# Centring the key projection by a mean made on TensorE, loads by partition halves, and new engine orders

**Profile.** One profiled execution on the slowest core, in us unless ns is written; L12 is line 12 of the kernel. 1 busy time (PEld: TensorE's weight loads), 2 busy tenths in 40 slices (PEclk: granted clock), 3 DMA queues, 4 the chain that ended last, 5 costly groups with the idle time before them and its releaser, 6 DMA issues.

```text
span 103.6 us, 1890 instructions
## 1 busy us (share of the span) xinstructions
PE 97.7 (94%) x620; PEld 86.4 (83%) x620; DVE 74.6 (72%) x194; ACT 49.8 (48%) x107; POOL 33.6 (32%) x60
## 2 busy tenths in 40 slices
PE   6999999989999999999999999999999999999930
PEld 6999896979997789887888888999988888899920
DVE  0455598999999989996841899999923014798980
ACT  0516997336288970177316932643204163721630
POOL 5005329539881069670600007005000040000540
PEclk9999999999999999999999999999999999999997
DMA  2999999900000000000000000000200002400066
GB/s 33 276 366 427 403 399 387 331 32 0 9 0 3 0 0 0 0 0 6 0 0 0 0 0 0 3 0 6 101 0 0 0 0 82 171 6 28 23 206 199
DMA packets 5465, 9.06 MB, mean 87 GB/s; under 512 B 464, under 2 KB 3408, under 8 KB 5456
## 3 DMA queue, kind: packets, MB, share of 16 engines
q1 hardware_dynamic: 4448, 6.77, 18.3%
q10 hardware_dynamic: 1008, 2.18, 5.9%
HBM read 6.85 MB, written 2.10 MB: 86 GB/s over the span
## 4 chain that ended last, share of the span: by engine, by line
PE 71%; DMA 10%; DVE 9%; SPq 2%; POOL 2%; issue 1%; ACT 1%; DVEq 0%; POOLq 0%; ACTq 0%
PE p_ring L1068 33%; PE p_ring L1120 11%; DMA XX<-xx 10%; PE p_ring L1147 9%; PE p_ring L1129 5%; PE p_slab L1046 4%; PE p_scores L993 2%; PE p_slab L1035 1%; PE p_slab L1036 1%; DVE X L782 1%; DVE st L679 1%; PE p_slab L1171 1%; PE p_scores L1171 1%; DVE st L617 1%; PE p_probsT L1011 1%
## 5 line engine op out<-in xcount | busy, mean ns | idle before, releaser
L457 ACT ACTIVATE gate<-p_ring,bias 128x512 f32<-128x512 f32 x24 | 16.4, 691 | 27.7 <-PE p_ring L1129 21.0
L1068 PE MATMUL p_ring<-HT_hi,W_lo 128*128 128x512 f32 (+1 forms) x56 | 15.7, 364 | 0.0
L1068 PE MATMUL p_ring<-HT_hi,W_hi 128*128 128x512 f32 (+1 forms) x56 | 15.7, 369 | 0.0
L1068 PE MATMUL p_ring<-HT_lo,W_hi 128*128 128x512 f32 (+1 forms) x56 | 14.8, 363 | 0.0
L1068 PEld LDWEIGHTS p_ring<-HT_hi,W_lo 128*128 128x128 f32 x56 | 9.8, 188 | 1.7
L1068 PEld LDWEIGHTS p_ring<-HT_lo,W_hi 128*128 128x128 f32 x56 | 9.6, 188 | 1.4
L1068 PEld LDWEIGHTS p_ring<-HT_hi,W_hi 128*128 128x128 f32 x56 | 9.1, 189 | 1.3 <-issue 0.2
L717 DVE SCALAR_TENSOR_TENSOR add<-gate 128x512 f32<-128x512 f32 x8 | 5.5, 687 | 5.4 <-ACT gate L457 5.4
L340 POOL TENSOR_TENSOR U_lo<-U,U_hi 128x256 fp32r<-128x256 f32 x8 | 6.2, 803 | 9.4 <-ACT U_hi L487 6.2
L737 DVE SCALAR_TENSOR_TENSOR C_lo<-C,C_hi 128x512 fp32r<-128x512 f32 x8 | 5.4, 683 | 4.2 <-ACT C_hi L466 4.2
L360 POOL TENSOR_TENSOR XX<-head,XX 128x512 f32<-128x512 f32 x2 | 2.6, 1296 | 17.8 <-ACT head L472 17.8
(11 more groups left out here) (146 smaller groups left out, 228.1 us busy)
## 6 DMA issues: line engine op xcount, KB each, us to landing
X<-x SPq DMA_DIRECT2D x2, 512.0 KB, 10.2
XX<-xT SPq DMA_DIRECT2D x2, 512.0 KB, 6.9
out<-XX SPq DMA_DIRECT2D x3, 256.0 KB, 2.2
out<-X SPq DMA_DIRECT2D x3, 256.0 KB, 2.2
XX<-xx ACTq DMA_DIRECT2D x2, 256.0 KB, 6.4
XX<-xx SPq DMA_DIRECT2D x2, 256.0 KB, 6.1
XX<-xx SPq DMA_DIRECT2D x1, 512.0 KB, 10.3
XX<-xx ACTq DMA_DIRECT2D x1, 512.0 KB, 10.4
```

The costliest lines, as they stand in the source:

```text
L457: nc.scalar.activation(gate[:, q, oc], p_ring[n % RING][:], ACT.Tanh, bias=bias[:, c:c + 1], scale=1.0 if q == 2 else 0.5).then_inc(s_act, 1)
L1068: last = mm(bank[:, half(h)], w[:, k, q, oc * P:(oc + 1) * P], ht[:, STEPS * g + t, k, half(h)], start=(start and k == 0), stop=(stop and ...
```

**Old kernel.**

| what | value |
|---|---|
| median of 3 runs | 104.99 us (104.83 to 105.17) |
| the profiled execution's own time | 105.29 us |
| its span in the trace | 103.6 us |
| PE busy | 97.7 us (94%) |
| DVE busy | 74.6 us (72%) |
| ACT busy | 49.8 us (48%) |
| POOL busy | 33.6 us (32%) |

**Reference program.**

```
def layernorm(x): return (x - mean(x)) / sqrt(var(x) + 1e-5)

T    = ctx @ W.T + b                          # (2, 77, 256)
att  = softmax(layernorm(x) @ T.T)            # (2, 1024, 77)
x    = x + relu(att @ ctx @ W.T + b)          # = relu(att @ T), rows of att sum to 1
n    = layernorm(x)
c    = in_c
for t in (0, 1):
    f = sigmoid(n[t] @ wf.T + c @ uf.T + bf)
    i = sigmoid(n[t] @ wi.T + c @ ui.T + bi)
    g = tanh   (n[t] @ wc.T + c @ uc.T + bc)
    c = f * c + i * g
out  = x + tanh(n @ wo.T + c @ uo.T + bo)
```

**Modification.** Three things are changed together. (1) The centred weights and bias are gone. PE makes the mean over the features of `T` in one more bank, from the bias and from the row means of the weights that DVE has anyway; ACT copies it to `T_mean`, and DVE computes `Tc_T = T + b - T_mean` from the banks that `T_T` is read from, so that `T_T` is copied after `Tc_T`. (2) Each of the two queues now loads one half of the partitions of slabs 0 and 1, rows and transposed input together, instead of one kind or one half of the tiles for all partitions. (3) The orders of all four compute engines are redone; the start is shown here, and the rest holds the same calls in another order. The first run of filling matmuls has 28 instead of 35.

```diff
 # sync queue (the scalar queue loads [HALF:] in the same way)
-                sp.dma_start(XX[:, 0, h, 0], xx[:, 0, h, 0]).then_inc(l_x[0, h], 16)
+                sp.dma_start(XX[0:HALF, 0, h], xx[0:HALF, 0, h]).then_inc(l_x[0, h], 16)
...
-            sp.dma_start(XX[:, 1, 0], xx[:, 1, 0]).then_inc(l_x[1, 0], 16)
+            sp.dma_start(XX[0:HALF, 1], xx[0:HALF, 1]).then_inc(l_x[1, 0], 16)
 # scalar
-            def tc_copy(oc):
-
-                act.wait_ge(s_tcps, oc + 1)
-                act.wait_ge(s_bc, 1)
-                nc.scalar.add(Tc_T[:, oc], p_tc[oc][:, 0:STEPS * KEYS], b_c[:, oc:oc + 1]).then_inc(s_tc, 1)
+            def t_mean():
+
+                act.wait_ge(s_tmps, 1)
+                nc.scalar.copy(T_mean[:], p_tmean[:, 0:STEPS * KEYS]).then_inc(s_tmean, 1)
             def t_copy(oc):
 
-                act.wait_ge(s_tps, KC)
+                act.wait_ge(s_tc, oc + 1)
...
+            t_mean()
+            t_copy(0)
             t_copy(1)
-            t_copy(0)
-            tc_copy(1)
-            t_rows_copy()
             u_hi(0)
             exponentials(0, 0)
+            t_rows_copy()
+            exponentials(0, 1)
+            probs_T_copy(0, 0, 2)
             t_hi()
-            probs_T_copy(0, 0, 2)
-            exponentials(0, 1)
+            probs_T_copy(0, 2, TILES)
             w_hi(0)
             w_hi(1)
-            probs_T_copy(0, 2, TILES)
             exponentials(1, 0)
             exponentials(1, 1)
             h_hi(0, 0)
-            w_head_hi()
+            u_hi(1)
+            probs_T_copy(1)
             h_hi(0, 1)
-            probs_T_copy(1)
 # vector
             def tc_copy(oc):
 
-                dve.wait_ge(s_tcps, oc + 1)
-                dve.wait_ge(s_bc, 1)
-                nc.vector.tensor_scalar(Tc_T[:, oc], p_tc[oc][:, 0:STEPS * KEYS], b_c[:, oc:oc + 1], None,
-                                        ALU.add).then_inc(s_tc, 1)
+                dve.wait_ge(s_tps, oc + 1)
+                dve.wait_ge(s_tmean, 1)
+                nc.vector.scalar_tensor_tensor(Tc_T[:, oc], p_t[oc][:, 0:STEPS * KEYS], vec[:, V_ATTN + oc:V_ATTN + oc + 1],
+                                               T_mean[:], ALU.add, ALU.subtract).then_inc(s_tc, 1)
...
-            w_centered(0)
-            w_centered(1)
-            bias_centered()
             stats1(0, 0)
             tc_copy(0)
+            tc_copy(1)
             stats1(0, 1)
             score_max(0, 0, 2)
             max_scaled(0, 0, 2)
             score_max(0, 2, TILES)
+            max_scaled(0, 2, TILES)
             reciprocal(0, 0, 2)
-            max_scaled(0, 2, TILES)
             normalise(0, 0, 2)
             stats1(1, 0)
-            stats1(1, 1)
-            t_lo()
             reciprocal(0, 2, TILES)
             normalise(0, 2, TILES)
+            stats1(1, 1)
             score_max(1)
+            t_lo()
+            residual(0, 0)
             max_scaled(1)
-            residual(0, 0)
+            residual(0, 1)
             stats2(0, 0)
-            residual(0, 1)
+            stats2(0, 1)
             reciprocal(1)
-            stats2(0, 1)
 # tensor
+            def keys_mean(k):
+
+                pe.wait_ge(l_cw[k], 16)
+                pe.wait_ge(s_wmean, k + 1)
+                last = mm(p_tmean[:, 0:STEPS * KEYS], w_mean[:, k, 0:1].to_broadcast([P, P]), CW[:, k, D:],
+                          start=False, stop=(k == KC - 1))
+                if k == KC - 1:
+                    last.then_inc(s_tmps, 1)
...
-            keep_warm(35, p_ring[0])
+            keep_warm(28, p_ring[0])
+            bias_mean()
+            keys_mean(0)
             t_transposed(CW, 0, p_t, s_tps)
-            keep_warm(1, p_ring[0])
-            bias_mean()
+            keys_mean(1)
             t_transposed(CW, 1, p_t, s_tps)
-            tc_transposed(0)
-            tc_transposed(1)
-            fill(3, p_rows, s_bc, 1)
+            keep_warm(8, p_ring[0])
+            fill(3, p_rows)
+            scores(0, 0, 2)
+            scores(0, 2, TILES)
             t_rows()
-            scores(0, 0, 2)
-            fill(2, p_uc0, s_bc, 1)
-            scores(0, 2, TILES)
             u_c0(0, 0)
-            fill(1, p_rows, s_trc, 1)
+            fill(2, p_rows, s_trc)
             u_c0(0, 1)
-            u_c0(0, 2)
             probs_turn(0, 0, 2)
             scores(1)
+            probs_turn(0, 2, TILES)
             attend(0, 0)
-            probs_turn(0, 2, TILES)
+            attend(0, 1)
+            u_c0(0, 2)
             u_c0(1, 0)
-            attend(0, 1)
```

More of the change, by code:

```diff
@@ L24 @@
 WIDE = 80
+HALF = P // 2
 AGAIN = P - KEYS
@@ L65, in build @@
         w_mean = sb("w_mean", [P, KC, 2])
-        W_c = sb("W_c", [P, KC, D])
-        b_c = sb("b_c", [P, KC])
+        T_mean = sb("T_mean", [P, STEPS * KEYS])
         T_rows = sb("T_rows", [P, STEPS, D])
@@ L119, in build @@
         p_t = (p_probsT, p_ring[3])
-        p_tc = (p_slab[0], p_slab[1])
+        p_tmean = p_slab[0]
         p_rows = p_ring[2]
-        p_bmean = p_ring[1]
         p_uc0 = p_ring[1]
@@ L167, in build @@
         l_cw = [sem(f"l_cw{k}") for k in range(KC)]
-        l_x = {(s, h): sem(f"l_x{s}_{h}") for s, h in ((0, 0), (0, 1), (1, 0), (1, 1), (2, 0), (3, 0))}
-        l_xT = {n: sem(f"l_xT{n}") for n in ("0_0", "0_1", 2, 3)}
+        l_x = {(s, h): sem(f"l_x{s}_{h}") for s, h in ((0, 0), (0, 1), (1, 0), (2, 0), (3, 0))}
+        l_xT = {n: sem(f"l_xT{n}") for n in (2, 3)}
         stored = [sem(f"stored{j}") for j in range(TILES)]
@@ L186, in build @@
         s_wmean = sem("s_wmean")
-        s_bmean = sem("s_bmean")
-        s_bc = sem("s_bc")
+        s_tmps = sem("s_tmps")
+        s_tmean = sem("s_tmean")
         s_tps = sem("s_tps")
         s_tT = sem("s_tT")
-        s_wc = sem("s_wc")
-        s_tcps = sem("s_tcps")
         s_trows = sem("s_trows")
@@ L372, in _ @@
             w_lo(0, 0)
-            t_mixed()
+            w_lo(0, 1)
             deviation2(0, 0)
             deviation2(0, 1)
-            w_head_lo(0)
-            w_lo(0, 1)
+            u_lo(1, 0)
+            t_mixed()
             w_lo(0, 2)
@@ L384, in _ @@
             deviation2(1, 1)
-            u_lo(1, 0)
+            deviation1(3)
+            w_head_lo(0)
+            w_head_lo(1)
             u_lo(0, 1)
@@ L391, in _ @@
             deviation2(2, 1)
-            deviation1(3)
-            w_head_lo(1)
             u_head_lo(0)
-            u_head_lo(1)
             deviation2(3, 0)
             deviation2(3, 1)
+            u_head_lo(1)
             output(0, 0)
@@ L408, in _ @@
             for h in range(2):
-                act.dma_start(XX[:, 0, h, 1], xx[:, 0, h, 1]).then_inc(l_xT[f"0_{h}"], 16)
+                act.dma_start(XX[HALF:, 0, h], xx[HALF:, 0, h]).then_inc(l_x[0, h], 16)
             act.dma_start(U[:, 1, 0:GATES], uT[:, 1, 0:GATES]).then_inc(l_u[1], 16)
-            act.dma_start(XX[:, 1, 1], xx[:, 1, 1]).then_inc(l_x[1, 1], 16)
+            act.dma_start(XX[HALF:, 1], xx[HALF:, 1]).then_inc(l_x[1, 0], 16)
             act.dma_start(W[:, 1, 0:GATES], wT[:, 1, 0:GATES]).then_inc(l_w[1], 16)
@@ L548, in _ @@
             gate_tanh(0, 0, 2)
+            gate_tanh(0, 0, 3)
             exponentials(2, 0)
             exponentials(2, 1)
-            gate_tanh(0, 0, 3)
             h_hi(1, 0)
@@ L554, in _ @@
             gate_tanh(0, 0, 4)
+            w_head_hi()
+            gate_tanh(0, 0, 5)
             probs_T_copy(2)
-            gate_tanh(0, 0, 5)
             probs_hi_again(2)
-            u_hi(1)
             c_hi(0, 0, 0)
@@ L561, in _ @@
             gate_tanh(0, 1, 0)
+            gate_tanh(0, 1, 1)
             h_hi(2, 0)
-            gate_tanh(0, 1, 1)
             gate_tanh(0, 1, 2)
@@ L566, in _ @@
             exponentials(3, 0)
+            u_head_hi()
             exponentials(3, 1)
-            u_head_hi()
+            probs_T_copy(3)
+            probs_hi_again(3)
             gate_tanh(0, 1, 3)
@@ L572, in _ @@
             gate_tanh(0, 1, 5)
-            probs_T_copy(3)
-            probs_hi_again(3)
             gate_tanh(1, 0, 0)
@@ L580, in _ @@
             gate_tanh(1, 0, 4)
+            h_hi(3, 0)
+            head_tanh(0, 0)
+            h_hi(3, 1)
+            gate_tanh(1, 0, 5)
             c_hi(1, 0, 0)
[L582 to L585, removed]
             c_hi(1, 0, 1)
+            head_tanh(0, 1)
             gate_tanh(1, 1, 0)
-            head_tanh(0, 1)
+            head_tanh(0, 2)
             gate_tanh(1, 1, 1)
-            head_tanh(0, 2)
             gate_tanh(1, 1, 2)
             gate_tanh(1, 1, 3)
-            head_tanh(0, TILES - 1, 0)
             gate_tanh(1, 1, 4)
             c_hi(1, 1, 0)
+            head_tanh(0, TILES - 1, 0)
             gate_tanh(1, 1, 5)
@@ L613, in stats1 @@
             def stats1(s, h):
-                dve.wait_ge(l_x[s, h if s < STEPS else 0], 16)
+                dve.wait_ge(l_x[s, h if s == 0 else 0], 32 if s < STEPS else 16)
                 for j in (2 * h, 2 * h + 1):
```

(233 more changed lines are left out.)

**Estimate beforehand.** PE was taken to bound the kernel from about 23 us on, its work unchanged; a dense stretch starting about 0.3 us earlier with the same DVE tail gave 104.99 - 0.3 = 104.7 us, between 103.9 and 105.6.

**Outcome.** New time over old: 1.112, so slower.

| what | before | after |
|---|---|---|
| median | 104.91 us (104.69 to 105.17, 4 runs) | 117.65 us (116.12 to 118.56, 4 runs) |
| the profiled execution's own time | 105.29 us | 117.28 us |
| span in the trace | 103.6 us | 115.5 us |
| mean granted TensorE clock | 0.994 | 0.89 |

The change makes the kernel slower: the ratio to before is 1.112, 95% interval 1.102 to 1.123. The ratio is taken from undisturbed runs, the medians from all four.

What follows compares the result with a forecast made beforehand.

Steps and rivals of the forecast that it cites:

- the load moves as many bytes as before: Load of slab 1: unchanged in bytes, so it lands near 12.9 us and slab 1 starts only then.
- at full clock: PE from about 23 us on: busy for all of the 23.00 and 25.00 us stretches read, work unchanged.
- The gain that was forecast: Dense PE stretch from about 23 us on: starts about 0.3 us earlier, with a tail of the same DVE work.
- indeed complete 0.3 us earlier: Key projection Tc_T, complete at 8.85 us before: expected some 0.3 to 0.5 us less.
- 0.2 to 0.3 us sooner: Transposes of H, made from 20.77 us on before: H comes some 0.2 to 0.3 us sooner.
- the 17.4 to 18.0 that was forecast: Exponentials of slab 1, from 17.45 us before: start between 17.4 and 18.0 us after the change.
- the gain would end in the wait for slab 1: Start of the kernel: most of the 0.3 to 0.5 us gained on Tc_T ends in a wait for DMA.
- can only open gaps: PE's work from about 23 us on: the new orders can only open gaps in it; no size given.
- The other side: Exponentials of slab 1, behind both weight casts on ACT, start 0.5 us late, delaying slab 2's scores and all PE: 105.5 us.

**Why the prediction was wrong.**

The forecast was 104.7 us, between 103.9 and 105.6; the kernel took 117.65.

**The main cause: loading by partition halves.** With slabs 0 and 1 loaded over all partitions again and nothing else changed, the kernel took 106.40 us; the kernel before with only its loads put into halves took 115.17. The step that failed was "the load moves as many bytes as before", from which slab 1 was put near 12.9 us. The bytes are the same, the rate is not: between 10 and 13 us the full DMA engines moved 254 GB/s instead of 414, and slab 1's statistics started at 16.73 us instead of 12.96. With even partitions on one queue and odd ones on the other, equal in bytes, packets and queues, it was 403 GB/s and 106.23 us. So here the range that each load spans decided, and two loads that together cover all partitions did not make up for it. The Trainium skill says so in "SBUF — State Buffer", section "Door 1: The DMA port swizzle": partitions 0 to 63 reach only 8 of the 16 ports, and its section on issuing two DMAs to hit both halves measured only 6% more for two at once. The trace agrees in kind, with 254 against 414 GB/s; which port served which packet no run here shows.

**The larger part of the price: TensorE's clock.** The prediction took PE's work as unchanged "at full clock"; the lost clock stood in its sum at nothing. It never asked what a late load does to the clock of an engine that has nothing else to do. PE was idle for 1.9 us on the key projection, complete at 9.31 us because its vector instructions stand behind row statistics that wait for slab 0 (the first scores started at 9.45 us), and for 2.1 us on the second half of `U` (until 14.10). The granted clock fell from 2.4 to 1.2 GHz at about 11.6 us and was full again only between 35 and 36 us, after the gate matmuls had begun at 33.64. In between every chain that passes through PE took about twice as long on it: the scores of slab 2 took 3.53 us instead of 1.98. With filling matmuls across both idle stretches, and the loads still slow, the clock stayed full and the kernel took 108.98 us; with the second stretch alone filled, the profiled execution lost the clock and had it back before 15 us, and the kernel took 108.58; with the first alone filled, it took 117.30. So what cost was the wait for `U` with no filling work in it. "TensorE: Matmul & The Clock Gate" in the Trainium skill, section "What's actually happening", has the throttled clock as the default that activity releases. The trace agrees in part: the full clock came back behind eighteen filling matmuls in a row, or behind the first gate matmuls, but not in the some 20 us before them in which PE was shown busy without a break.

**The sum.** By medians: 117.65 - 108.98 = 8.7 us for the clock, 108.98 - 106.40 = 2.6 us for late data at full clock, and 106.40 - 104.91 = 1.5 us for the centring and the orders. By the ratios to the kernel before (1.112, 1.033 and 1.016) it is 8.3, 1.7 and 1.7 us. The parts are good to about a microsecond, since the landing of slab 1 moved between 15.5 and 17.3 us from kernel to kernel.

**The gain that was forecast.** A start of the dense stretch 0.3 us earlier did not come even with whole loads. The key projection was then indeed complete 0.3 us earlier (8.51 us instead of 8.85) and the first scores started 0.5 us sooner (8.65 instead of 9.16), and slab 1 arrived as before. But the rows of the first transposes were made from 20.76 us against 20.77, not 0.2 to 0.3 us sooner, and the first gate matmuls started at 23.14 us against 23.10. The inverse deviations of slab 1 ran at 15.87 to 17.32 us instead of ending at 16.71, and the exponentials of slab 1 started at 18.07 us, outside the 17.4 to 18.0 that was forecast, and the scores of slab 2 at 19.91 instead of 19.30. That the gain would end in the wait for slab 1 was right; the 0.3 us that were to be left of it behind that wait were not there.

**The orders.** The prediction also said that the new orders "can only open gaps" in PE's work, and gaps there were. With whole loads PE lost about 0.5 us between 46 and 48 us waiting for the normalised rows of slab 2: POOL now makes the low parts of six weight blocks (38.05 to 42.7 us) ahead of that slab's inverse deviations, and finished these at 44.45 and 47.06 us, where the kernel before had them at 42.73 and 44.27. PE's last matmul ended at 100.05 us instead of 99.22, and the tail behind it was the same 4.4 us. The rest of the 1.5 us is not placed, and the centring was not run apart from the orders.

**The other side.** The worst case named was 105.5 us, by exponentials of slab 1 that come 0.5 us late behind the weight casts on ScalarE. With whole loads they did come 0.6 us late, but the wait that ended last was for their bias from VectorE, and the gate matmuls were not later for it. That case reasoned about orders; the danger was in the one part of the change taken as neutral.

**What to carry to other kernels.**

Let every load that is on the path span the whole partition range. Splitting a tile over the queues by kind, by tiles or by interleaved partitions kept the rate here; splitting it by lower and upper half gave 254 instead of 414 GB/s on equally busy DMA engines. Where inputs arrive late, give TensorE filling work in a free bank across each long wait: 18 filling matmuls, ahead of data that was late anyway, were worth 8 to 9 us. When a change moves any load, look at what PE does while it waits and what runs behind it: here a lost clock came back only behind those 18 matmuls or at the gate matmuls.

**What the runs showed of the hardware that was not expected.**

- The DMA engines' busy share did not tell a slow load: between 6 and 9 us and between 10 and 13 us it was 0.99 to 1.05 in all eight kernels, at rates from 253 to 414 GB/s.
- A load by halves can also hold up what stands behind it. The second half of `U`, loaded over all partitions and queued behind slab 0 on ScalarE's queue, landed 11.2 us after its issue in the kernel after and 8.4 in the kernel before; the first half, on SyncE's queue, took 8.2 us in both. The row of the kernel after stands first:

```profile
U<-uT ACTq DMA_DIRECT2D x1, 384.0 KB, 11.2
...
U<-uT ACTq DMA_DIRECT2D x1, 384.0 KB, 8.4
```

- The clock was halved behind a single wait of 1.9 to 2.1 us, while waits of 0.7 to 1.0 us in the kernels with whole and with interleaved loads left it full. In the kernel after PE then ran small float32 matmuls, transposes and a few fillings without a break from 14.1 to 33 us, all at 1.2 GHz. With eighteen filling matmuls in a row from 12.29 us on, it was back at 2.4 GHz before 15 us.
- At full clock, with slab 1 landing 2.4 us late (15.47 against 13.03 us), the kernel took 2.6 us longer (108.98 against 106.40; 1.7 by the ratios): here late data alone cost no more than about its delay.
